# Mamba-2 block with a mixture of experts: the expert stage with batched routing, loads issued ahead, and the up product copied by ScalarE

### Which function is being tuned?

```python
x = x + layernorm(mamba2(layernorm(x)))            # stage one
h = layernorm(x)                                   # 4096 x 1024 per core
scores = softmax(h @ router_w)                     # 8 experts
w = top4(scores + router_bias), weights renormalised
routed = sum_e w_e * (silu(h @ gate_w[e]) * (h @ up_w[e])) @ down_w[e]   # 512 wide each
shared = (silu(h @ s_gate_w) * (h @ s_up_w)) @ s_down_w                  # 2048 wide
x = x + layernorm(routed + shared)                 # stage two
```

### What does the change do?

In stage two only:
- the router's matmuls of all four chunks go to one bank, and its chain works on all four chunks at once; maxima and sums over 8 experts are three pairwise operations in place of one reduction; the four transposes stand behind the first expert of the group;
- the shared quarters come first, then the routed experts;
- hT and de4 have two buffers; de4's second one holds the down weights of experts 4 to 7 for the whole stage; hT and the first two experts' weights of the next group are issued in the third down pass, de4's first buffer after the first pass and at the end of the group;
- ScalarE copies the up product out of PSUM to bf16, VectorE multiplies from SBUF, and the scratch has three slots;
- small tiles live in nw_bc, which stage one no longer needs.

```diff
+        hT = [[bsb(f"hT{s5}_{d}", [128, GT], BF16) for d in range(8)]
+              for s5 in range(2)]
+        de4 = [bsb(f"de4{s5}", [128, 16 * DM], BF16) for s5 in range(2)]
...
+        for dc in range(8):
+            hT_ld_set[0] = p.dma("sync", lambda e, d=dc: e.dma_start(
+                out=hT[0][d], in_=hb_d[0:GT, d * 128:(d + 1) * 128],
+                transpose=True))
+        for j in range(4):
+            p.dma("sync", lambda e, i=j, j=j: e.dma_start(
+                out=de4[0][:, j * 4 * DM:(j + 1) * 4 * DM], in_=down_bd[i]))
+        for j in range(4):
+            p.dma("sync", lambda e, i=4 + j, j=j: e.dma_start(
+                out=de4[1][:, j * 4 * DM:(j + 1) * 4 * DM], in_=down_bd[i]))
+        gu_pre = {0: emit_gu_load(8, 0), 1: emit_gu_load(9, 1)}
...
+        pe_order = [8, 9, 10, 11, 0, 1, 2, 3, 4, 5, 6, 7]
...
+            bD.acquire()
...
+            p.wait("tensor", "sync", hT_ld_set[hs])
+            for tcg in range(CPG):
                 for kc in range(8):
...
+            def router_chain(q=q, pe_r=pe_r):
                 p.wait("vector", "tensor", pe_r)
+                v_cp = p.sig("vector", lambda e: e.tensor_copy(
+                    out=c32g, in_=PD[:, 0:4 * NEXP]))
+                bD.release("vector", v_cp)
+                p.sig("vector", lambda e: e.tensor_tensor(
+                    r3(c16), r3(c32g)[:, :, 0:4], r3(c32g)[:, :, 4:8], OP.max))
...
+            for idx, pe_i in enumerate(pe_order):
+                wb = idx % 2
+                if idx == 0:
+                    v_w = router_chain()
+                elif idx == 1:
+                    p.wait("scalar", "vector", v_w)
+                    s_wc = p.sig("scalar", lambda e: e.activation(
+                        out=w8c, in_=w_q, func=AF.Copy))
...
+                        for t4 in range(4):
+                            bB0.acquire()
+                            p.wait("tensor", "scalar", s_wc)
+                            t_wt = p.sig("tensor", lambda e, t=t4: e.transpose(
...
+                            w8T_v = p.sig("vector", lambda e, t=t4: e.tensor_copy(
...
+                    s_cp = p.sig("scalar", lambda e, b=bku, d=slot: e.activation(
+                        out=sus[d], in_=b.ap, func=AF.Copy))
+                    bku.release("scalar", s_cp)
+                    p.wait("vector", "scalar", s_cp)
                     if pe_i < NEXP:
-                        v_a1 = p.sig("vector", lambda e, b=bku: e.tensor_tensor(
-                            scr512b, scr512, b.ap, OP.mult))
-                        bku.release("vector", v_a1)
+                        v_a1 = p.sig("vector", lambda e, d=slot: e.tensor_tensor(
+                            scr512b, sgs[d], sus[d], OP.mult))
...
             for ps_i in range(3):
-                p.wait("sync", "tensor", de4_pe_guard)
...
-                p.wait("tensor", "sync", d_ld)
+                dbuf = 1 if ps_i == 1 else 0
...
+                elif ps_i == 0:
+                    p.wait("tensor", "sync")
+                elif ps_i == 2:
+                    p.wait("tensor", "sync")
+                    if q + 1 < ngroups and PRE_HT:
+                        p.wait("sync", "tensor", hT_guard[1 - hs])
+                        for dc in range(8):
+                            hT_ld_set[1 - hs] = p.dma(
...
+                    if q + 1 < ngroups and PRE_GU:
+                        p.wait("sync", "tensor", gw_pe_guard[0])
+                        gu_pre[0] = emit_gu_load(8, 0)
+                        p.wait("sync", "tensor", gw_pe_guard[1])
+                        gu_pre[1] = emit_gu_load(9, 1)
...
+                if PRE_DE4 and ps_i == 0:
+                    p.wait("sync", "tensor", pass_sig[0])
+                    for j in range(4):
+                        p.dma("sync", lambda e, s=j, j=j: e.dma_start(
+                            out=de4[0][:, j * 4 * DM:(j + 1) * 4 * DM],
+                            in_=sd_bd[:, s * 4 * DM:(s + 1) * 4 * DM]))
...
+            if PRE_DE4 and q + 1 < ngroups:
+                p.wait("sync", "tensor", pe_down_last)
+                for j in range(4):
+                    p.dma("sync", lambda e, i=j, j=j: e.dma_start(
+                        out=de4[0][:, j * 4 * DM:(j + 1) * 4 * DM], in_=down_bd[i]))
```

More of the change, by code:

```diff
@@ L33 @@
 EPS_RMS = 1e-12
+PRE_HT = True
+PRE_GU = True
+PRE_DE4 = True
+TWT_PD7 = False
 ENGS = ("sync", "tensor", "vector", "scalar", "gpsimd")
@@ L909, in build_core @@
             nc.sbuf_tensor(name, list(shape), dt)).ap()
-        hT = [bsb(f"hT{d}", [128, GT], BF16) for d in range(8)]
+        hT = [[bsb(f"hT{s5}_{d}", [128, GT], BF16) for d in range(8)]
+              for s5 in range(2)]
         gw = [bsb(f"gw{i}", [128, 8 * IEXP], BF16) for i in range(2)]
         uw = [bsb(f"uw{i}", [128, 8 * IEXP], BF16) for i in range(2)]
-        de4 = bsb("de4", [128, 16 * DM], BF16)
+        de4 = [bsb(f"de4{s5}", [128, 16 * DM], BF16) for s5 in range(2)]
         actAll = bsb("actAll", [128, NPE * 4 * 512], BF16)
[L916 to L920, removed]
+        sgs = [bsb(f"sgs{i}", [128, 512], BF16) for i in range(3)]
+        sus = [bsb(f"sus{i}", [128, 512], BF16) for i in range(3)]
+        nw32 = nw_bc.bitcast(F32)
+        c32a = nw32[:, 0:32]
+        c32b = nw32[:, 32:64]
+        c32g = nw32[:, 64:96]
+        c16 = nw32[:, 96:112]
+        c8w = nw32[:, 112:120]
+        c4m = nw32[:, 120:124]
+        c4s = nw32[:, 124:128]
+        scr512b = nw_bc[:, 1024:1536]
         w_q = bsb("w_q", [128, 4 * NEXP])
-        w8c = bsb("w8c", [128, NEXP], BF16)
+        w8c = bsb("w8c", [128, 4 * NEXP], BF16)
         w8T = bsb("w8T", [16, GT], BF16)
@@ L930, in build_core, with emit_gu_load @@
         p.sig("vector", lambda e: e.memset(w8T, 0.0))
+        def emit_gu_load(pe_i, b):
+            if pe_i < NEXP:
+                p.dma("sync", lambda e, i=pe_i, b=b: e.dma_start(
+                    out=gw[b], in_=gate_bd[i]))
+                return p.dma("sync", lambda e, i=pe_i, b=b: e.dma_start(
+                    out=uw[b], in_=up_bd[i]))
+            sp = pe_i - NEXP
+            p.dma("sync", lambda e, s=sp, b=b: e.dma_start(
+                out=gw[b].rearrange("q (dc m) -> q dc m", dc=8),
+                in_=sg_bd.rearrange("q (dc m) -> q dc m", dc=8)[:, :, s * 512:(s + 1) * 512]))
+            return p.dma("sync", lambda e, s=sp, b=b: e.dma_start(
+                out=uw[b].rearrange("q (dc m) -> q dc m", dc=8),
+                in_=su_bd.rearrange("q (dc m) -> q dc m", dc=8)[:, :, s * 512:(s + 1) * 512]))
+        hT_ld_set = [0, 0]
+        hT_guard = [0, 0]
+        for dc in range(8):
[9 more added lines that the diff above has]
+        gu_pre = {0: emit_gu_load(8, 0), 1: emit_gu_load(9, 1)}
         dn_banks = [(Bank(p, PA), (bA0, bA1)), (Bank(p, PB), (bB0, bB1)),
@@ L934, in build_core @@
         out_st = [0, 0]
-        hT_pe_guard = 0
+        de4_guard = [0]
         w8T_pe_guard = 0
@@ L938, in build_core @@
         gw_pe_guard = [0, 0]
-        de4_pe_guard = 0
-        silu_v_guard = 0
+        slot_guard = [0, 0, 0]
         x1_v_guard = [0, 0]
-        for q in range(ngroups):
[L944 to L954, removed]
-                for kc in range(8):
[L956 to L959, removed]
+        slot_i = 0
@@ new lines, in build_core @@
+        pe_order = [8, 9, 10, 11, 0, 1, 2, 3, 4, 5, 6, 7]
+        r3 = lambda ap: ap.rearrange("p (g x) -> p g x", g=CPG)
+        bcm = c4m.unsqueeze(2).broadcast_to([128, CPG, NEXP])
+        bcs = c4s.unsqueeze(2).broadcast_to([128, CPG, NEXP])
+        for q in range(ngroups):
+            hs = q % 2
+            bD.acquire()
+            if not PRE_HT and q > 0:
+                p.wait("sync", "tensor", hT_guard[hs])
+                for dc in range(8):
+                    hT_ld_set[hs] = p.dma(
+                        "sync", lambda e, d=dc, qq=q, ss=hs: e.dma_start(
+                            out=hT[ss][d],
+                            in_=hb_d[qq * GT:(qq + 1) * GT, d * 128:(d + 1) * 128],
+                            transpose=True))
+            p.wait("tensor", "sync", hT_ld_set[hs])
+            pe_r = 0
+            for tcg in range(CPG):
+                for kc in range(8):
+                    fn = lambda e, t=tcg, k=kc, ss=hs: e.matmul(
+                        PD[:, t * NEXP:(t + 1) * NEXP],
+                        hT[ss][k][:, t * CH:(t + 1) * CH],
+                        rw[:, k * NEXP:(k + 1) * NEXP],
+                        start=(k == 0), stop=(k == 7))
+                    if tcg == CPG - 1 and kc == 7:
+                        pe_r = p.sig("tensor", fn)
+                    else:
@@ L969, in build_core @@
[L969 to L976, removed]
@@ L1007, in build_core @@
[L1007 to L1016, removed]
@@ L1017, in build_core @@
[L1017 to L1025, removed]
@@ new lines, in router_chain @@
+                p.sig("vector", lambda e: e.tensor_tensor(
```

(115 more changed lines are left out.)

88 lines of the change are left out of this document (30 added, 58 removed).

### What did one profiled run look like?

The page is one execution under the profiler, slowest core; times in us unless marked ns, Lnnn a source line. Parts: engine busy times, 40 slices in busy tenths (PEclk is TensorE's granted clock), DMA queues, the critical chain, the costliest instruction groups (busy, mean ns, idle before and its releaser), DMA issues.

```text
span 8175.2 us, 55210 instructions; the slowest of 8 cores (8126.0 to 8175.2 us)
## 1 busy us (share of the span) xinstructions
PE 3702.9 (45%) x15046; PEld 1440.2 (18%) x15046; DVE 2392.3 (29%) x4057; ACT 1115.0 (14%) x1986; POOL 582.3 (7%) x590
## 2 busy tenths in 40 slices
PE   0042242252242342333322422758595858586676
PEld 0010010010010110111100100323232323232332
DVE  0034234234233333432432332312222121313131
ACT  0021121121121121211211211101010110101010
POOL 1001111011011011011011011000000000000000
PEclk9985575575565665665655755879797979797887
DMA  9910310300311202212112113333232333233332
GB/s 107 119 49 22 71 44 24 78 29 24 81 34 31 70 30 44 61 34 47 55 30 65 45 29 72 109 115 124 98 124 99 122 108 129 103 108 116 120 107 95
DMA packets 405999, 608.05 MB, mean 74 GB/s; under 512 B 227472, under 2 KB 310064, under 8 KB 375872
## 3 DMA queue, kind: packets, MB, share of 16 engines
q1 hardware_dynamic: 329808, 421.95, 16.5%
q0 software_dynamic: 75888, 182.58, 10.5%
HBM read 531.11 MB, written 139.98 MB: 82 GB/s over the span
## 4 chain that ended last, share of the span: by engine, by line
PE 37%; DVE 23%; issue 10%; DMA 10%; ACT 8%; SPq 6%; another core or an unknown queue 3%; DVEq 1%; ACTq 0%; POOL 0%; POOLq 0%
PE PA L1068 9%; PE PB L1078 8%; SPq L826 3%; PE PA L1139 2%; DVE Mp L713 2%; DVE xdt L241 2%; PE PD L1139 2%; PE PB L1139 2%; PE PC L1139 2%; DVE tmp1k L241 2%; ACT es L707 2%; DMA x_d<-x_t 2%; PE PA L542 2%; DMA z_sil<-z_d 1%
## 5 line engine op out<-in xcount | busy, mean ns | idle before, releaser
L472 PE MATMUL PA<-lnuT,W_in_sb 128*128 128x512 bf16 x1152 | 403.8, 517 | 985.2 <-DMA lnuT<-lnu_d 689.3
L1068 PE MATMUL PA<-hT,gw 128*128 128x512 bf16 x3072 | 792.2, 405 | 0.0
L1078 PE MATMUL PB<-hT,uw 128*128 128x512 bf16 x3072 | 745.9, 387 | 0.0
L307 DVE TENSOR_REDUCE stat<-PA 128x1 f32<-128x1024 f32 x16 | 19.6, 1224 | 1540.5 <-PE PD L1139 910.4
L1088 ACT ACTIVATE scr<-PA 128x512 bf16<-128x512 f32 x384 | 229.3, 597 | 1269.2 <-PE PA L1068 1267.4
L1095 DVE TENSOR_TENSOR scr512b<-scr,PB 128x512 bf16<-128x512 bf16 x256 | 175.9, 687 | 732.1 <-PE PB L1078 712.9
L713 DVE SCALAR_TENSOR_TENSOR Mp<-es,CBTm 128x512 bf16<-128x512 bf16 x256 | 198.9, 777 | 633.1 <-ACT es L707 633.1
L1068 PEld LDWEIGHTS PA<-hT,gw 128*128 128x128 bf16 x3072 | 308.7, 102 | 403.4 <-issue 103.4
L725 PE MATMUL PC<-xdt,Mp 128*128 128x64 bf16 x1024 | 95.3, 233 | 625.0 <-DVE Mp L713 625.0
L1078 PEld LDWEIGHTS PB<-hT,uw 128*128 128x128 bf16 x3072 | 307.9, 100 | 387.6 <-issue 63.5
L472 PEld LDWEIGHTS PA<-lnuT,W_in_sb 128*128 128x128 bf16 x1152 | 130.5, 121 | 1256.3 <-issue 1210.1
(11 more groups left out here) (245 smaller groups left out, 4926.1 us busy)
## 6 DMA issues: line engine op xcount, KB each, us to landing
gw<-gate_bd SPq DMA_DIRECT2D x64, 1024.0 KB
uw<-up_bd SPq DMA_DIRECT2D x64, 1024.0 KB
de<-down_bd SPq DMA_DIRECT2D x64, 1024.0 KB
u_t<-u SPq DMA_DIRECT2D x64, 512.0 KB
wout_b<-W_outT POOLq DMA_DIRECT2D x128, 256.0 KB, 8.3
gw<-sg_bd SPq DMA_DIRECT2D x32, 1024.0 KB
uw<-su_bd SPq DMA_DIRECT2D x32, 1024.0 KB
de<-sd_bd SPq DMA_DIRECT2D x32, 1024.0 KB
```

The costliest lines, as they stand in the source:

```text
L472: fn = lambda e, f=fc, k=kc, b=bank, gb=gb: e.matmul(b.ap, W_inT[:, k * DPROJ + DIN + f * 128: k * DPROJ + DIN + (f + 1) * 128], lnuT[gb][ ...
L1068: fn = lambda e, i=ic, k=kc, b=bkg, w=wb: e.matmul(b.ap, gw[w][:, k * 512 + i * 128:k * 512 + (i + 1) * 128], hT[k], start=(k == 0), stop= ...
L1078: fn = lambda e, i=ic, k=kc, b=bku, w=wb: e.matmul(b.ap, uw[w][:, k * 512 + i * 128:k * 512 + (i + 1) * 128], hT[k], start=(k == 0), stop= ...
```

### What were the times without the change?

| what | us |
|---|---|
| time, median of 2 runs | 8313.56 (8184.62 to 8442.50) |
| the profiled execution's own time / its span | 8176.75 / 8175.2 |
| stage two, from its first hT load (5092.56) to the end | about 3083 |
| one group (first gate load at 5862.49, of the next group at 6241.40) | 379 |
| one shared expert (loads at 6054.18 and 6067.99) | 13.8 |
| one routed expert (loads at 5954.35 and 5988.40 are two apart) | 17.0 |
| mean granted TensorE clock, core 0 to core 7 | 0.716 to 0.721 |
| ScalarE silu, 128x512 from PSUM | 0.597 each |
| VectorE product, 128x512 with one operand in PSUM | 0.687 each |

### What was predicted before the run?

The tensor engine was taken to set the pace of stage two, every gap on the path: 55 us a group, 440 us over eight groups, less 25 us at the start, from 8185 us to about 7770 us; predicted 7775 us, between 7690 and 7890.

### What happened to the run time?

The kernel now needs 5.7% less time.

The changed kernel takes 7954.98 us in the median of 11 runs (7728.07 to 8102.51); beside them the kernel before takes 8329.70 us (10 runs, 8173.82 to 8550.00). The ratio is 0.9428, 95% interval 0.9349 to 0.9507: 5.7% faster. In many executions one die or both ran at a lower granted clock and took some per cent longer, so the ratios leave those executions out, and stage two is read on the cores of the higher clock. The profiled execution took 7724.39 us, with spans of 7688.5 to 7722.8 us on the eight cores, where the kernel before had 8176.75 us.

The account below looks back on a forecast made before the run.

Parts of the forecast that it names:

- Router, one batched chain that runs under the first expert: Second stage: four serial softmax and top-4 rounds become one batched chain under the first shared expert; gain 31 us a group.
- Down weights in two buffers: Before the first bank of down matmuls: both transfer waits and some half-speed matmuls go; gain 27 us a group.
- Turn of the group: Between groups: no gain, as the router's wait also counts four down loads, 12.3 us long; the 33.2 us stay.
- Start: Ahead of the first router stand 12 MB of loads: a loss of 25 us.
- The copy of the up product: ScalarE's copy before the multiply frees bank PC later; idle before weight broadcasts, 14.0 us a group, grows about 3 us.
- The strongest way to be slower, less clock for a TensorE that pauses less: Matmuls at clock 0.8, not near 1.0, cost 62 us a group, kernel about 8270 us; chance of slower 0.01.

### Why was the prediction right?

The forecast was 7775 us, between 7690 and 7890 us, from a sum of 415 us. The profiled execution took 7724.39 us, and stage two became 414 us shorter on core 2 and 430 us by the medians of the eight cores. The main cause is that two idle stretches of TensorE, the pacing engine of stage two, are gone. Ahead of the router's transposes it waited 302.1 us and now waits 25.7 us; ahead of the down matmuls it waited 210.2 us and now 20.0 us. With the serial router put back alone, stage two took 242 us longer; with the down weights back in one buffer alone, 167 us longer, all on core 2. Together that is 409 of the 414 us.

- **Router, one batched chain that runs under the first expert, forecast 31 us a group, 248 us in all: right.** (The forecast's own terms, 38.0 less 1.5 and 4.5 us, give 32 us.) The idle time ahead of the transposes fell by 276 us, 34.5 us a group; putting the serial router back cost 242 us, as TensorE's busy time was 15 us less with it and the wait ahead of the router's matmuls 18 us shorter. With the batched chain left in but put ahead of the first expert, stage two was 64 to 87 us longer: that is what hiding it is worth, and the other 155 to 178 us are batching. What stays is 3.2 us of idle time a group at the four transposes, 1.2 us of it for ScalarE and 2.0 us for the copies between them.
- **Down weights in two buffers, forecast 27 us a group, 216 us in all: right.** The waits fell by 190.2 us and the first bank's busy time by 27.7 us, 218 us together. Part of it is spent again at the turn and at the start (the points below), so that putting the one buffer back cost only 167 us on core 2 (166 to 189 us on cores 0 to 5).
- **Turn of the group, forecast "nothing": the reason was right, the size was off.** The turn is TensorE's wait between the last down matmul of a group and the router of the next. Four down loads do end it in the place of the hT loads, but they landed 17.1 us after the first was issued, not 12.3 us. On core 2 the turn went from 32.7 to 37.5 us, 34 us in all (on core 5 from 33.6 to 35.6 us, 14 us in all). Moving the loads into the next group brought the turn to 30.6 us and stage two 42 to 62 us down, with 7690 us for the kernel. That early hT brings nothing was true of the balance against the kernel before, not of its worth in this kernel: loaded at the turn behind the down loads, it cost 58 to 65 us.
- **Start, forecast a loss of 25 us: 40 us.** TensorE's first wait for loads was 66.6 us and is 106.8 us now. The first router now waits for 12 MB more, and the loads took longer than I had assumed; 8 MB fewer took 24 us off.
- **The copy of the up product, forecast 3 us a group: right as idle time, nearly nothing in the time.** The wait ahead of the broadcasts grew from 112.0 to 134.5 us. Taking the copy out gave those 27 us back and changed stage two by -14 to +3 us on the eight cores, -4 us in the median: with pauses of 1.91 us in place of 2.39 us, 8 matmuls behind every second pause ran at half speed (3.44 in place of 1.90 us), and a new wait of 13.8 us for bank PB appeared.
- **The strongest way to be slower, less clock for a TensorE that pauses less: it went the other way.** The granted clock of stage two rose from 0.85 to 0.91 (1 is 2.4 GHz, 0.5 is 1.2 GHz), and the same 9568 matmuls took 43.7 us less. With the sixteen stops ahead of the down matmuls their half-speed restarts went too, 27.7 us of it; the other 16 us, 12.4 of them in the gate matmuls (782.0 to 769.6 us), the sum did not have. The Trainium skill, "TensorE: Matmul & The Clock Gate", Part 1, has it that the throttled state is the default and activity releases it. The trace agrees, with fewer pauses and 0.91 in place of 0.85.

That the sum of 415 us meets the 414 us of core 2 is luck in part, as the errors cancel: 34 us lost at the turn and 15 us more at the start, against 28 us more idle time gone at the router and 16 us less busy time. The distance of 50 us from 7724 to 7775 us has other parts: 13 us of it are the base and the rounding (8185 us where the profiled execution took 8176.75 us, 7775 us for a sum of 7770 us). Some 31 us are the slowest core of before, core 5, whose stage two was that much longer than core 2's (3082.6 and 3051.7 us), and 8 us are the end of stage one.

VectorE's multiply became shorter by its operands alone, 0.687 us with one in PSUM and 0.425 us with both in SBUF as bf16. The Trainium skill, "VectorE: DVE Perf Modes", The perf-mode tier table, gives a two-tensor operation twice the rate in bf16 from SBUF and the base rate with a PSUM operand; the trace agrees in direction, with a factor of 1.6 at 512 elements. It bought no time: the copy of 0.60 us stands in the same chain, and with it the pause ahead of each broadcast was 2.39 us in place of 1.91 us.

### What carries over to other kernels?

Look for the engine that paces a stage and price each of its waits by its own row: two waits, 302 us and 210 us, gave the gain, while 0.26 us off each multiply gave nothing, as a copy of 0.60 us came into the chain that ends the wait. When a wait counts all loads of a queue, every load that is issued early is also waited for early: place it behind a wait that it doesn't share, and ask what stands at the point where it must have landed. Where a chain of tiny operations must be waited for, batch it first (155 to 178 us here) and then put independent matmuls over it (64 to 87 us).

### What did the runs show of the hardware that I had not expected?

- Pauses of TensorE of the same length have different prices. After 1.91 us, 8 matmuls of 512 columns took 3.44, 1.90 and 3.39 us in turn; in the changed kernel, with pauses of 2.39 us, one routed expert in a stretch of five showed it (granted clock 0.91 in that one, 1.00 in the other four). A shorter pause was not cheaper. Stretches of the changed kernel on core 2, two routed experts one after the other:

```profile
6217.00:6235.20 18.20, 15.78 (x65) 6.60 (x65) 4.45 (x8) 4.78 (x8) 0.00 (x0) 0.91 0.32 116
6235.20:6252.00 16.80, 14.29 (x65) 6.27 (x65) 4.45 (x8) 4.80 (x9) 0.00 (x0) 1.00 0.33 126
```

- Eight DMA transposes that took 10.6 us to issue with no other loads ahead of them took 19.07 us behind four loads of 1 MB, and those four loads took 17.1 us at the turn, beside output stores, where they took 12.3 us in the kernel before. At that turn the last addition of x1 on VectorE waited 4.50 us as well. By the program it waits for the output stores issued so far, and its x1 load had landed before; so the third store, issued at 6089.54, landed near 6099.7, after some 10 us. Which of the stores and loads holds up which was not tried apart.
